# Three index tiles converted by ScalarE between its affine halves, in place of GpSimd

## Chip, core and metric

The kernel runs on one core of a Trainium2 chip. The metric is device time in microseconds of one execution. The core's engines are TensorE (PE, with its weight loads as PEld), VectorE (DVE), ScalarE (ACT), GpSimd (POOL) and SyncE (SP, which here only issues DMAs). Each works through its own queue in order; semaphores order them among each other.

## What is computed

One adaLN block in float32 on x of shape (2, 2048, 512): a normed projection with rope, relu, tanh and group norm ("attention" in the code), added to x, then a feed-forward part whose weights are given as indices into a table of 16 values.

```python
h = _layernorm(x) * (1 + ca) + sa
x = x + ga * _L0_attn_ref(h, ...)          # group_norm(tanh(relu(rope(h @ W_Q)) + hh_b))
h = _layernorm(x) * (1 + cb) + sb
w = lut[idx]                               # gate_idx, up_idx (1376 x 512), down_idx (512 x 1376)
h = silu(h @ w_gate.T) * (h @ w_up.T)
x = x + gb * (h @ w_down.T)
```

## The kernel before

The feed-forward weights have to be built from the indices, 33 tiles ("chunks", w = 0 to 32) of 128 x 512. The first 22 (SUMMED) are built as sums, while the attention of batch 0 runs and just behind it; the other 11 are built by selection during the first feed-forward pass. A summed tile w goes through five hands:

1. SP loads its indices (int32, 128 x 1024) into `idx_sum[w % 2]` (`load_idx`, L258), two DMAs of 256 KB, once tile w-2 has been converted.
2. Someone converts them to float16 with a shift added, into `idx16[w % 2]` (`half_idx`). This needs the masks of tile w-2 to be done, as they read that buffer, and the load. ScalarE has a `half_idx` (L554) and GpSimd has one (L421). Tiles 0 to 16 are ScalarE's, tiles 17 to 21 GpSimd's. ScalarE counts on the semaphore `idx16_ready`, GpSimd on `idx16_late`.
3. VectorE makes 8 masks, 128 x 1024 in float16, with `is_equal` (`masks`, `entry_mask`, L834), once the sum of tile w-2 has been taken.
4. TensorE sums them over 16 matmuls of 128 x 512 into two PSUM banks (`sum_chunk`, L1152), once the masks of w are there and tile w-2 has been evicted from these banks.
5. ScalarE evicts the result in four instructions of 64 x 512 into `w_all` (`summed_out`, L562).

The stretch that matters follows the last attention block of batch 0. Blocks 0 and 1 of the feed-forward input have to be normed, transposed and split at the same time. For each, VectorE computes statistics (the masks of 15 and 16 are interleaved with them), ScalarE norms (`norm`, L500), TensorE transposes (`transpose_x`, L1118, in two halves), ScalarE applies the affine step from PSUM into `h32` (L510) and makes the high part in float16 (L517), and GpSimd subtracts it to make the low part (`split_lo`, L427). `affine` runs in halves (k = 0, 1 and k = 2, 3), each two L510 and two L517. Its L510 for k of 2 and more waits for the low part of k-1. The transposes of block 1's first half wait for all of block 0's affine results, those of its second half for block 1's first affine results.

The order is written out by hand in each engine's program, with w = AHEAD * NB = 16:

- GpSimd: convert 17, 18; low parts of block 0; convert 19, 20; low parts of block 1, first half; convert 21; low parts of block 1, second half.
- ScalarE: norm block 0, evict 15, affine block 0 first half, norm block 1, evict 16, affine block 0 second half, evict 17, affine block 1 first half, evict 18, affine block 1 second half, evict 19, 20, 21.
- TensorE: sum 15, transposes, sum 16, transposes, sum 17, transposes, sum 18, transposes, sums 19, 20, 21. Then it waits for all 22 tiles and begins the gate/up matmuls (`gate_up`, L1163).
- VectorE: statistics with masks 15, statistics with masks 16, masks 17 to 21, then two gate rows and the first bit mask for tile 22 (`low_bit`, L840).

Of the kernel before, what the change touches and what calls it, by code (L numbers as in the profile page):

```python
# [41 lines left out]
NB = T // BLK  # L42
# [13 lines left out]
AHEAD = 4  # L56
SUMMED = AHEAD * NB + 6
# [33 lines left out]
def reach(eng, sem, value):  # L91

    if not isinstance(value, int) or value > 0:
        eng.wait_ge(sem, value)


def build(nc, x, wq, hh_b, gn_w, gn_b, lut, idx, c_t, wmod, cos, sin, out):
# [6 lines left out]
    with ExitStack() as ctx:  # L104
        def sb(name, shape, dt):
            return ctx.enter_context(nc.sbuf_tensor(name, shape, dt))
# [15 lines left out]
        h2 = [sb(f"h2_{h}", [P, S, K, BLK], F16) for h in range(2)]  # L122
# [35 lines left out]
        def bank(i):  # L158
            return ps[:, i * BLK:(i + 1) * BLK]
# [66 lines left out]

        ACT_IDX = AHEAD * NB + 1
        LN_A = [0, 1, 2, 3, 8, 9, 10, 11]  # L230
        LN_B = [4, 5, 6, 7, 12, 13, 14, 15]
        R_A = [0, 1, 2, 3, 6, 7, 8, 9]
# [4 lines left out]
        def _(sp):  # L237
# [12 lines left out]
            def load_idx(w, par):  # L250

                if isinstance(w, int) and w < SUMMED:
                    if w - 1 <= ACT_IDX:
                        reach(sp, idx16_ready, w - 1)
                    else:
                        sp.wait_ge(idx16_late, w - 1 - ACT_IDX)
                    for d in range(2):
                        sp.dma_start(idx_sum[par][d * HALF:(d + 1) * HALF],  # L258
                                     idx[w].rearrange("(h p) n -> p h n", h=2)).then_inc(idx_in[par], 16)
                else:  # L260
                    reach(sp, idx_used, w - 1 - SUMMED)
                    sp.dma_start(idx_sel[par], idx[w] if isinstance(w, int) else
                                 idx[bass.ds(w, 1)].squeeze(0)).then_inc(idx_in[par], 16)
# [24 lines left out]
            load_mod(CA)  # L288
            load_x(x_toks[0, 0], 0)
            load_idx(0, 0)  # L290
            load_idx(1, 1)
            load_mod(GA)
            sp.dma_start(cosT[:], cos).then_inc(rope_in, 16)
# [4 lines left out]
            for w in range(2, AHEAD):  # L298
                load_idx(w, w % 2)
# [32 lines left out]
            sp.wait_ge(x2_rest, 16 * (K - 2))  # L332

            sp.wait_ge(lo_ready, K * (LN_B[1] + 1))
            sp.wait_ge(idx16_late, SUMMED - ACT_IDX)
            for w in (SUMMED, SUMMED + 1):
                load_idx(w, w % 2)
            with sp.Fori(SUMMED // 2 + 1, NCH // 2) as i:
# [61 lines left out]
        def _(pool):  # L400
# [16 lines left out]
            def half_idx(w, par):  # L417

                reach(pool, onehot_ready, w - 1)
                pool.wait_ge(idx_in[par], (w - par) * 16 + 32)  # L420
                nc.gpsimd.tensor_scalar(idx16[par], idx_sum[par], shift[:], None, ALU.add).then_inc(idx16_late, 1)  # L421

            def split_lo(m, hi, lo, halves=(0, 1)):

                for k in (2 * h + i for h in halves for i in range(2)):
                    pool.wait_ge(hi_ready, K * m + k + 1)
                    nc.gpsimd.tensor_tensor(lo[:, k], h32[:, k % 2], hi[:, k], ALU.subtract).then_inc(lo_ready, 1)  # L427
# [29 lines left out]
            w = AHEAD * NB  # L457
            half_idx(w + 1, 1)
            half_idx(w + 2, 0)
            split_lo(LN_B[0], h2[0][:, 0], h2[1][:, 0])  # L460
            half_idx(w + 3, 1)
            half_idx(w + 4, 0)
            split_lo(LN_B[1], h2[0][:, 1], h2[1][:, 1], (0,))
            half_idx(w + 5, 1)
            split_lo(LN_B[1], h2[0][:, 1], h2[1][:, 1], (1,))

            pool.wait_ge(gt_ready, K * NB)
            pool.wait_ge(x2_rest, 16 * (K - 2))
# [1 line left out]
            w = SUMMED  # L470
# [23 lines left out]
        def _(act):  # L494
            def norm(m, x_=xa):

                ls = ln_sb[:, m % 2]
                act.wait_ge(ln_stats, m + 1)
                for a in range(A):
                    ins = nc.scalar.activation(x_[:, a], x_[:, a], ACT.Identity,  # L500
                                               bias=ls[:, 3, a:a + 1], scale=ls[:, 2, a:a + 1])
                ins.then_inc(xn_ready, 1)

            def affine(m, scale, shift, b, dest, dest_free, banks=TB, halves=(0, 1)):

                for k2 in (2 * h for h in halves):
                    for k in (k2, k2 + 1):
                        act.wait_ge(xt_ready, K * m + k + 1)
                        reach(act, lo_ready, K * m + max(k - 1, 0))
                        nc.scalar.activation(h32[:, k % 2], bank(banks[k % len(banks)]), ACT.Identity,  # L510
                                             bias=vec[:, shift, k, b:b + 1], scale=vec[:, scale, k, b:b + 1]) \
                          .then_inc(h32_ready, 1)
                    for k in (k2, k2 + 1):
                        act.wait_ge(h32_ready, K * m + k + 1)
                        if k == 0:
                            dest_free()
                        nc.scalar.activation(dest[:, k], h32[:, k % 2], ACT.Copy).then_inc(hi_ready, 1)  # L517
# [38 lines left out]
            def summed_out(w, par):  # L556

                act.wait_ge(w_sum, w + 1)
                for half in range(2):
                    rows = slice(half * HALF, (half + 1) * HALF)  # L560
                    for h in range(2):
                        ins = nc.scalar.activation(W[h][rows, bass.ds(w * BLK, BLK)],  # L562
                                                   bank(GU[2 * par + half])[h * HALF:(h + 1) * HALF], ACT.Copy)
                ins.then_inc(w_built, 1)
# [61 lines left out]
            w = AHEAD * NB  # L626
# [4 lines left out]
            affine(LN_B[0], CB, SB, 0, h2[0][:, 0], lambda: None, halves=(0,))  # L631
            act.wait_ge(x2_next, 16)
            norm(LN_B[1], xb)
            summed_out(w, 0)
            affine(LN_B[0], CB, SB, 0, h2[0][:, 0], lambda: None, halves=(1,))
            summed_out(w + 1, 1)
            affine(LN_B[1], CB, SB, 0, h2[0][:, 1], lambda: None, halves=(0,))
            summed_out(w + 2, 0)
            affine(LN_B[1], CB, SB, 0, h2[0][:, 1], lambda: None, halves=(1,))
            for i in range(3, 6):  # L640
# [7 lines left out]
            w = SUMMED + 1  # L648
# [67 lines left out]
        def _(dve):  # L716
# [103 lines left out]
            def masks(w, par):  # L820

                masks_free(w)
                for v_ in range(V):
                    entry_mask(par, v_)

            def masks_free(w):
                reach(dve, w_sum, w - 1)
                if w < ACT_IDX:
                    dve.wait_ge(idx16_ready, w + 1)
                else:  # L830
                    dve.wait_ge(idx16_late, w + 1 - ACT_IDX)

            def entry_mask(par, v_):
                ins = v.tensor_scalar(onehot[par][:, v_], idx16[par], float(v_), None, ALU.is_equal)  # L834
# [158 lines left out]
            def attn_block(q, half, last):  # L993
                w = AHEAD * q
                masks(w + 1, 1)
                rope_relu(q, q, 0); rope_relu(q, q, 1); center(q, 0); rope_relu(q, q, 2); center(q, 1)
                if not last:
                    stats(q + 1)
                rope_relu(q, q, 3)
                sum_squares(q, 0); center(q, 2); sum_squares(q, 1); center(q, 3)  # L1000
                if not last:
                    masks(w + 2, 0)
                sum_squares(q, 2); sum_squares(q, 3)
                if last:
                    group_scale(q, 0)
                    masks(w + 2, 0)
                else:
                    masks_free(w + 3)
                    group_scale(q, 0, 1)
                    masks(w + 4, 0)  # L1010
                if q == NB - 2:
                    scales_of_ffn()
                if last:
                    dve.wait_ge(xt_ready, K * NB)
                    dve.wait_ge(x2_out, 16 * (NB - 1))
                residual(q, half, (xa[:, A - 1], xb[:, A - 1]) if last else ())
# [5 lines left out]
            w = AHEAD * NB  # L1022
            dve.wait_ge(x2_ready, K * NB)
            masks_free(w - 1)
            stats(LN_B[0], xa, 1)
            masks_free(w)
# [9 lines left out]
            w = SUMMED  # L1036
# [329 lines left out]
```

## Time and profile before

| | us |
|---|---|
| median of 3 runs | 1061.77 (1061.48 to 1063.47) |
| profiled execution, device time | 1063.87 |
| its span | 1061.6 |
| TensorE busy | 960.3 (90%) |
| VectorE busy | 603.0 (57%) |
| ScalarE busy | 410.0 (39%) |
| GpSimd busy | 185.2 (17%) |

All views are of one profiled execution, times in us from the start of its span. Busy time of TensorE includes matmuls in the pipeline, so 90% does not mean 90% of peak. An idle time stands with what released the engine. The granted clock is the share of TensorE's full speed (2.4 GHz) that it was given; 0.5 is 1.2 GHz.

### The profile page before, as it was taken

Reading aid. Unit: us, or ns where it says so; the run is one execution under the profiler, and the core shown is the slowest. Engines: PE = TensorE matmul, PEld = TensorE weight load, DVE = VectorE, ACT = ScalarE, POOL = GpSimd, SP = SyncE. Lnnn points to the kernel's source line nnn. Section 1 sums busy time; section 2 is a strip of 40 time slices with the busy share of each in tenths; the row PEclk is TensorE's granted clock in tenths of the full one; section 3 lists DMA queues with packets and bytes.
Section 4 is the critical chain, followed back from the end, with each engine's and each line's share of the span. In section 5 each row is a group of like instructions: output and inputs, shape, how many; then the busy total and the mean of one; then the engine's idle time right before and its main releaser. Section 6 shows DMA issues by size and latency. Waiting matters only on the chain.

```text
span 1061.6 us, 13109 instructions
## 1 busy us (share of the span) xinstructions
PE 960.3 (90%) x4480; PEld 464.8 (44%) x4480; DVE 603.0 (57%) x1384; ACT 410.0 (39%) x621; POOL 185.2 (17%) x156
## 2 busy tenths in 40 slices
PE   5869669977888988999899999999999999999998
PEld 5534326433333433444444444444444444444443
DVE  5599995997589874334887876322222432222312
ACT  2365854566554633224543532332222421222200
POOL 3111202036456540112202200110000101000000
PEclk9989887988899999999999999999999999999999
DMA  8667363531001021234235114222000112000011
GB/s 291 214 178 218 68 185 64 178 100 40 20 20 30 20 80 50 80 110 119 40 119 158 32 48 159 80 70 89 0 0 0 55 44 102 0 0 0 1 40 40
DMA packets 33740, 83.40 MB, mean 79 GB/s; under 512 B 2977, under 2 KB 2977, under 8 KB 30625
## 3 DMA queue, kind: packets, MB, share of 16 engines
q1 hardware_dynamic: 32544, 74.47, 21.4%
q0 software_dynamic: 1152, 8.39, 4.3%
q8 instruction: 22, 0.36, 0.1%
q14 instruction: 22, 0.17, 0.0%
HBM read 63.98 MB, written 18.87 MB: 78 GB/s over the span
## 4 chain that ended last, share of the span: by engine, by line
PE 68%; DVE 17%; issue 6%; ACT 5%; DMA 1%; SPq 1%; POOL 1%; DVEq 0%; ACTq 0%; POOLq 0%
PE ps L1163 27%; PE ps L1197 22%; PE ps L1130 7%; PE ps L1152 4%; DVE hid L834 3%; PE ps L1118 2%; DVE R L856 2%; PE ps L1175 2%; PE ps L1210 2%; DMA w_all<-wmod_dram 1%; DVE hd L865 1%; ACT R L571 1%; DVE st L750 1%; ACT w_all L562 1%; PE ps L1142 1%
## 5 line engine op out<-in xcount | busy, mean ns | idle before, releaser
L1163 PE MATMUL ps<-h,w_all 128*128 128x512 f16 x1920 | 424.7, 383 | 18.8 <-DVE hd L865 16.3
L1163 PEld LDWEIGHTS ps<-h,w_all 128*128 (+1 forms) x1920 | 188.5, 99 | 252.3 <-issue 19.5
L1197 PE MATMUL ps<-w_all,hid 128*128 128x512 f16 x1056 | 231.1, 381 | 4.7 <-DVE w_all L1047 4.7
L1197 PEld LDWEIGHTS ps<-w_all,hid 128*128 128x128 f16 x1056 | 103.6, 98 | 129.5 <-DVE w_all L1047 5.2
L865 DVE SCALAR_TENSOR_TENSOR hd<-ps,col,sg 128x512 f32<-128x512 f32 x80 | 59.9, 748 | 149.5 <-ACT sg L532 149.5
L532 ACT ACTIVATE sg<-ps,col 128x512 f32<-128x512 f32 x80 | 54.6, 682 | 181.8 <-PE ps L1163 181.1
L890 DVE SCALAR_TENSOR_TENSOR hd<-ps,col,gbB 128x512 f32<-128x512 f32 x32 | 24.0, 751 | 148.4 <-PE ps L1197 148.1
L1152 PE MATMUL ps<-hid,w_all 128*128 128x512 f16 x352 | 90.1, 419 | 12.9 <-DVE hid L834 12.9
L547 ACT ACTIVATE hid<-hd 128x512 f16<-128x512 f32 (+1 forms) x88 | 55.0, 628 | 113.0 <-DVE hd L865 99.7
L1130 PE MATMUL ps<-WQ,work 128*128 128x512 f16 x384 | 89.1, 394 | 4.0 <-DVE col L980 3.1
L427 POOL TENSOR_TENSOR h<-h,h 128x512 f16<-128x512 f32 x32 | 37.3, 1186 | 306.5 <-ACT h L517 306.5
L500 ACT ACTIVATE xa<-xa,ln_sb 128x512 f32<-128x512 f32 x60 | 43.9, 802 | 111.4 <-DVE ln_sb L760 111.4
L834 DVE TENSOR_SCALAR hid<-hid 128x1024 f16<-128x1024 f16 x176 | 77.5, 497 | 7.3 <-POOL hid L421 5.7
L427 POOL TENSOR_TENSOR work<-h,work 128x512 f16<-128x512 f32 x32 | 41.0, 1300 | 227.9 <-ACT work L517 227.9
L883 DVE TENSOR_TENSOR hid<-hd,hid 128x512 f32 (+1 forms) x66 | 45.3, 691 | 51.5 <-ACT hid L547 51.5
L510 ACT ACTIVATE h<-ps,vec 128x512 f32<-128x512 f32 x64 | 48.0, 775 | 53.1 <-PE ps L1118 35.2
L1118 PE MATMUL ps<-ident,xa 128*128 128x128 f32 x240 | 36.0, 301 | 32.2 <-ACT h L510 26.9
L1152 PEld LDWEIGHTS ps<-hid,w_all 128*128 128x128 f16 x352 | 37.3, 107 | 62.4 <-issue 15.5
L562 ACT ACTIVATE w_all<-ps 64x512 f16<-64x512 f32 x88 | 51.9, 590 | 31.6 <-PE ps L1152 30.6
L1130 PEld LDWEIGHTS ps<-WQ,work 128*128 128x128 f16 x384 | 38.4, 101 | 53.0 <-issue 12.3
L1118 PEld LDWEIGHTS ps<-ident,xa 128*128 128x128 f32 x240 | 30.4, 155 | 39.1 <-ACT h L510 30.1
L1210 PE MATMUL ps<-cT,w_all 128*128 128x2 f32 x160 | 30.3, 326 | 11.0 <-DMA w_all<-wmod_dram 11.0
(112 smaller groups left out, 840.6 us busy)
## 6 DMA issues: line engine op xcount, KB each, us to landing
R<-x_dram SPq DMA_DIRECT2D x16, 1024.0 KB, 6.9
xa<-x_dram SPq DMA_DIRECT2D x14, 1024.0 KB, 6.2
hid<-idx_dram SPq DMA_DIRECT2D x44, 256.0 KB, 6.9
R<-bias_dram POOLq DMA_DIRECT2D x8, 1024.0 KB, 8.4
out_dram<-R SPq DMA_DIRECT2D x32, 256.0 KB, 2.2
x_dram<-R SPq DMA_DIRECT2D x7, 1024.0 KB, 5.0
w_all<-wmod_dram SPq DMA_DIRECT2D x6, 1024.0 KB, 15.2
h<-idx_dram SPq DMA_DIRECT2D x11, 256.0 KB, 2.6
```

What stands on the lines that cost most here:

```text
L427: nc.gpsimd.tensor_tensor(lo[:, k], h32[:, k % 2], hi[:, k], ALU.subtract).then_inc(lo_ready, 1)
L532: nc.scalar.activation(sg[:, s], bank(GU[2 * s]), ACT.Silu, scale=c_is).then_inc(silu_ready, 1)
L547: nc.scalar.activation(hid[0][:, bass.ds((j * S + s) * BLK, BLK)], hd[:, s], ACT.Copy) \
L562: ins = nc.scalar.activation(W[h][rows, bass.ds(w * BLK, BLK)], bank(GU[2 * par + half])[h * HALF:(h + 1) * HALF], ACT.Copy)
L834: ins = v.tensor_scalar(onehot[par][:, v_], idx16[par], float(v_), None, ALU.is_equal)
L865: v.scalar_tensor_tensor(hd[:, s], bank(GU[2 * s + 1]), c_kappa, sg[:, s], ALU.mult, ALU.mult) \
L1118: ins = nc.tensor.transpose(bank(banks[k % len(banks)])[:, a * P:(a + 1) * P], x_[:, a, k * P:(k + 1) * P], ident[:])
L1130: ins = nc.tensor.matmul(bank(QY[a % 2]), hq[hp][:, k, a * P:(a + 1) * P], WQ[wp][:, k], start=(k == 0 and i == 0), stop=(k == K - 1 and i ...
L1152: ins = nc.tensor.matmul(bank(GU[2 * par + half]), diag[:, v_], onehot[par][:, v_, half], start=v_ == 0, stop=v_ == V - 1)
L1163: ins = nc.tensor.matmul(bank(GU[2 * s + t]), W[wp][:, bass.ds(at, P)], h2[hp][:, s, k], start=(k == 0 and i == 0), stop=(k == K - 1 and i ...
L1197: ins = nc.tensor.matmul(bank(QY[par]), hid[hp][:, bass.ds(at, P)], W[wp][:, w_at:w_at + BLK], start=(j == 0 and i == 0), stop=(j == J - 1 ...
L1210: ins = nc.tensor.matmul(bank(to)[:, at:at + BATCH], mod_w[s][:, k, kb * P:(kb + 1) * P], cT[:, k], start=k == 0, stop=k == K - 1)
```

## The change

Tiles 17 and 18 stay with GpSimd. Tiles 19, 20 and 21 go to ScalarE, each ahead of the eviction that follows an affine step or the norm: 19 ahead of evicting 16, 20 ahead of evicting 17, 21 ahead of evicting 18. GpSimd makes the low parts of block 1 in one call. The semaphore waits of SP and VectorE on a converted tile are put into a helper, since ScalarE's count now has a gap of two tiles.

```diff
-        ACT_IDX = AHEAD * NB + 1
+        POOL_IDX = (AHEAD * NB + 1, AHEAD * NB + 2)
+
+        def idx_converted(eng, w):
+
+            if w in POOL_IDX:
+                eng.wait_ge(idx16_late, POOL_IDX.index(w) + 1)
+            else:
+                reach(eng, idx16_ready, w + 1 - (len(POOL_IDX) if w > POOL_IDX[-1] else 0))
+
@@ load_idx, SP
-                    if w - 1 <= ACT_IDX:
-                        reach(sp, idx16_ready, w - 1)
-                    else:
-                        sp.wait_ge(idx16_late, w - 1 - ACT_IDX)
+                    if w > 1:
+                        idx_converted(sp, w - 2)
@@ SP, ahead of the loads of the selected tiles
-            sp.wait_ge(idx16_late, SUMMED - ACT_IDX)
+            sp.wait_ge(idx16_ready, SUMMED - len(POOL_IDX))
@@ GpSimd
             half_idx(w + 1, 1)
             half_idx(w + 2, 0)
             split_lo(LN_B[0], h2[0][:, 0], h2[1][:, 0])
-            half_idx(w + 3, 1)
-            half_idx(w + 4, 0)
-            split_lo(LN_B[1], h2[0][:, 1], h2[1][:, 1], (0,))
-            half_idx(w + 5, 1)
-            split_lo(LN_B[1], h2[0][:, 1], h2[1][:, 1], (1,))
+            split_lo(LN_B[1], h2[0][:, 1], h2[1][:, 1])
@@ ScalarE
             norm(LN_B[1], xb)
+            half_idx(w + 3, 1)
             summed_out(w, 0)
             affine(LN_B[0], CB, SB, 0, h2[0][:, 0], lambda: None, halves=(1,))
+            half_idx(w + 4, 0)
             summed_out(w + 1, 1)
             affine(LN_B[1], CB, SB, 0, h2[0][:, 1], lambda: None, halves=(0,))
+            half_idx(w + 5, 1)
             summed_out(w + 2, 0)
             affine(LN_B[1], CB, SB, 0, h2[0][:, 1], lambda: None, halves=(1,))
@@ masks_free, VectorE
-                if w < ACT_IDX:
-                    dve.wait_ge(idx16_ready, w + 1)
-                else:
-                    dve.wait_ge(idx16_late, w + 1 - ACT_IDX)
+                idx_converted(dve, w)
```

## Rows read from the trace of the kernel before

**Rows 1.** Page, part 1: busy time, share of the span, instructions.

```profile
PE 960.3 (90%) x4480; PEld 464.8 (44%) x4480; DVE 603.0 (57%) x1384; ACT 410.0 (39%) x621; POOL 185.2 (17%) x156
```

**Rows 2.** Chain that ended last, by time, 234 to 245: start, us, what.

```profile
239.81 1.16 POOL h L427
240.96 2.83 POOL hid L421
...
243.89 1.26 DVE hid L834
```

**Rows 3.** Who waited for whom, VectorE, 205 to 285: us in total, times, longest.

```profile
DVE hid L834 <- POOL hid L421: 5.7, 1, 5.7
```

**Rows 4.** Timeline of GpSimd: start, us, instructions, [idle before <- releaser].

```profile
228.92 3.03 POOL L421 TENSOR_SCALAR hid<-hid,shift 128x1024 f16<-128x1024 int32 x1 [4.75 <-DVE hid L834]
...
238.69 2.27 POOL L427 TENSOR_TENSOR h<-h,h 128x512 f16<-128x512 f32 x2 [4.15 <-ACT h L517]
240.94 5.77 POOL L421 TENSOR_SCALAR hid<-hid,shift 128x1024 f16<-128x1024 int32 x2
246.68 2.60 POOL L427 TENSOR_TENSOR h<-h,h 128x512 f16<-128x512 f32 x2
250.34 3.31 POOL L421 TENSOR_SCALAR hid<-hid,shift 128x1024 f16<-128x1024 int32 x1 [1.05 <-DVE hid L834]
```

**Rows 5.** Timeline of TensorE's matmuls, same columns; L1152 is a tile's sum.

```profile
221.26 5.31 PE L1152 MATMUL ps<-hid,w_all 128*128 128x512 f16 x16 [3.40 <-DVE hid L834]
...
228.88 3.63 PE L1152 MATMUL ps<-hid,w_all 128*128 128x512 f16 x16 [1.44 <-DVE hid L834]
...
235.55 3.63 PE L1152 MATMUL ps<-hid,w_all 128*128 128x512 f16 x16 [2.16 <-DVE hid L834]
...
250.29 13.35 PE L1152 MATMUL ps<-hid,w_all 128*128 128x512 f16 x48 [5.92 <-DVE hid L834]
266.13 17.32 PE L1163 MATMUL ps<-h,w_all 128*128 128x512 f16 x72 [2.49 <-ACT w_all L562]
```

**Rows 6.** Windows: busy us per engine, granted clock (PEclk column), DMA share, GB/s.

```profile
221.50:225.00 3.50, 3.50 (x10) 1.29 (x9) 3.42 (x8) 2.45 (x4) 2.67 (x1) 0.52 0.01 2
...
250.25:255.80 5.55, 5.50 (x14) 1.95 (x15) 5.55 (x8) 0.94 (x2) 5.46 (x3) 0.50 0.01 3
...
266.10:269.40 3.30, 3.27 (x8) 1.19 (x9) 0.00 (x0) 0.00 (x0) 0.46 (x1) 0.50 0.00 0
```

**Rows 7.** Timeline of ScalarE, 234 to 266 us.

```profile
234.23 2.39 ACT L562 ACTIVATE w_all<-ps 64x512 f16<-64x512 f32 x4
236.65 1.45 ACT L510 ACTIVATE h<-ps,vec 128x512 f32<-128x512 f32 x2
...
239.21 2.40 ACT L562 ACTIVATE w_all<-ps 64x512 f16<-64x512 f32 x4
241.63 1.45 ACT L510 ACTIVATE h<-ps,vec 128x512 f32<-128x512 f32 x2
...
244.01 2.39 ACT L562 ACTIVATE w_all<-ps 64x512 f16<-64x512 f32 x4
...
263.68 2.40 ACT L562 ACTIVATE w_all<-ps 64x512 f16<-64x512 f32 x4 [1.05 <-PE ps L1152]
```

**Rows 8.** ScalarE's conversions in the whole trace, ns min/median/max.

```profile
L554 ACT ACTIVATE hid<-hid,shift x17: 1132/1147/1150, 19.9 to 211.2; 128x1024 f16<-128x1024 int32 x17
```

**Rows 9.** DMA issues of SP: tile 20; issues of 224 to 254, us to landing.

```profile
231.97 1.25 SPq L258 DMA_DIRECT2D hid<-idx_dram  x2
...
hid<-idx_dram SPq DMA_DIRECT2D x6, 256.0 KB, 3.7
```

**Rows 10.** Timeline of VectorE: masks (L834) undisturbed, masks 19 to 21, first bit.

```profile
208.45 2.76 DVE L834 TENSOR_SCALAR hid<-hid 128x1024 f16<-128x1024 f16 x8
...
243.89 15.53 DVE L834 TENSOR_SCALAR hid<-hid 128x1024 f16<-128x1024 f16 x24 [5.72 <-POOL hid L421]
...
264.35 0.43 DVE L840 TENSOR_SCALAR sq<-h 128x512 int32<-128x512 int32 x1
```

## Prediction, on record before the change was run

> **What bounds the kernel now.** I read four views, from coarse to fine. The page's engine shares come first: TensorE is busy for 960.3 us of a span of 1061.6 us [rows 1], so what is to be won lies in stretches where TensorE stands, and a stretch that grows shorter moves everything behind it. The change touches one such stretch, the passage from the attention of the first batch to its feed-forward part, some 221 to 266 us. Next comes the chain of the work that ended last, in order of time. The reader is to see that around 240 us it goes through GpSimd's last low part of block 0 (L427), then through a conversion of 2.83 us by GpSimd (L421), and from there into VectorE's masks [rows 2]. The list of who waited for whom says the same from VectorE's side: the masks waited once, 5.7 us, for that conversion [rows 3]. The timelines of the engines then give the cause. GpSimd's queue is in order: conversion 18 from 228.92 us, the low parts of block 0's second half from 238.69, conversions 19 and 20 from 240.94 (5.77 us), two low parts from 246.68, conversion 21 from 250.34 [rows 4]. Conversion 19 has its data and a free buffer long before 240.94; it stands behind low parts whose input ScalarE makes late. TensorE pays: it stands 5.92 us before 250.29, and sum 19 then runs at a granted clock of 0.50, that is 1.2 GHz [rows 5, 6]. After that TensorE does sums 19, 20 and 21 in one go of 13.35 us, ScalarE evicts the last one (2.40 us from 263.68), and the first gate/up matmul starts at 266.13 [rows 5, 7]. That start is the mark that I move; all that follows hangs on it.
>
> **What the change does, part by part.** Removed from GpSimd: conversions 19, 20 and 21. One took 2.83 to 3.31 us [rows 2, 4]. Conversions 17 and 18 stay, so up to the masks of 17 nothing moves: they end when sum 17 can start, at 235.55 [rows 5].
>
> Added on ScalarE: three conversions. It made the first 17 at 1.132 to 1.150 us each [rows 8], the same operation on the same shape, so I take 1.15, and the bounds differ by too little to matter. All three lie in ScalarE's queue ahead of evictions that TensorE waits for, so their cost counts in full wherever ScalarE is the pace. They also add waits. Conversion 19 waits for the masks of 17, as its buffer holds tile 17. ScalarE comes to it at 234.2, where eviction 16 begins now, right behind the norm of block 1 [rows 7], and the masks end at 235.5: 1.3 us in which the eviction of 16, the second half of block 0 and all that is queued behind stand. It has no cover. Conversion 20 waits for the masks of 18 and for the load of tile 20. That load was issued at 231.97 and 232.6, a load lands after 3.7 us, so about 236.4 [rows 9]; ScalarE needs it at about 241.7. No wait. Conversion 21 waits for the masks of 19 and for tile 21, whose load SP now issues after conversion 19, at 236.7 instead of 243.8, landing at 241; needed at 247.6. No wait. SP's queue is thus ahead of before in each step.
>
> Now the walk along ScalarE from 235.55. One eviction with its issue gap is 2.42 us (234.23 to 236.65). One affine half is 2.56 us (236.65 to 239.21) or 2.38 (241.63 to 244.01); I take 2.47 [rows 7]. Conversion 19 ends at 236.7, eviction 16 at 239.1, block 0's second half at 241.6, conversion 20 at 242.7, eviction 17 at 245.1, block 1's first half at 247.6, conversion 21 at 248.8, eviction 18 at 251.2, block 1's second half at 253.7, eviction 19 at 256.1. As a sum: 235.55 + 3 x 1.15 + 4 x 2.42 + 3 x 2.47 = 256.1. Sum 21 may start only then, as eviction 19 frees its banks. It takes 3.63 us at the full clock (16 matmuls from 235.55) [rows 5]: 259.8 with the handover. Its eviction of 2.42 us ends at 262.2, and the first gate/up matmul starts at about 262.3. Against 266.13 that is 3.8 us earlier. Successive ScalarE instructions overlap a little at their ends, which would make a conversion worth 1.07 and not 1.15 us; then it is 4.1. I take 4.0.
>
> Does anything else come later than ScalarE? The masks of 19 start when sum 17 is done and frees their buffer, 239.2. Eight masks take 2.76 us undisturbed [rows 10]. With two low parts of GpSimd beside them they take longer: the 24 masks from 243.89, beside conversions and low parts of GpSimd, took 15.53 us, 5.2 per tile [rows 10]. Bounds for the masks of 19: done at 242 to 244.4. Sum 18 now stands behind block 1's first transposes, which wait for block 0's last affine result (two L510 after 239.1, 1.45 us, so 240.5 [rows 7]); with 0.9 us for the transposes it runs from about 241.5 to 245.2. The second transposes of block 1 wait for affine results at about 245.9 and 246.6 (245.1 and half or all of 1.45 us), so sum 19 starts at about 247.1 instead of 250.29, with its masks ready 3 us earlier, and ends at 250.8 if the clock is full. Eviction 19 would take it from 253.7: slack 2.9 us. The masks of 20 run from 245.3, those of 21 from 250.8, and end by 256 at the upper bound of 5.2 us: just in time for sum 21 at 256.1. Sum 20 runs from 251.3 to 254.9, and its eviction fits before 259.8. The last two low parts of block 1 follow its high parts at about 253.7 and take 1.3 us each (2.60 for two [rows 4]), so they end by 256.3, with 6 us of cover. VectorE's gate rows and the first bit mask, 5.4 us behind the last masks (259.42 to 264.78) [rows 10], end by about 261.5 at the latest: cover of nearly 1 us, and the bit mask is not needed before the first chunk is built.
>
> So the stall on GpSimd goes (5.7 us), and what is late next is ScalarE: 3.45 us of conversions and 1.3 us of wait are the price, and the full clock in sum 19 gives part of it back. Profiled execution: 1063.87 us for a span of 1061.6, so 1059.9 for one like it. The profiled execution is 2.1 us above the median of the three runs, 1061.77 us, and I put the forecast on the median: 1061.77 - 4.0 = 1057.8 us.
>
> **A rule against the change.** The rows show that TensorE, after standing 3.40, 5.92 and 2.49 us, ran its next matmuls at 0.50 to 0.52 of full clock, and that after 1.44 and 2.16 us it did not [rows 5, 6]. The Trainium skill, "Perfetto Trace Analysis", section "Matmul Optimizations", asks for matmuls back to back in batches, as the engine's power follows its use. Now sums 19 to 21 are one batch of 48; after the change they are split by gaps of about 1.3, 0.7, 0.5 and 1.2 us. By the rows these gaps are too short to cost a clock, and my sum stands. By that section of the Trainium skill the batch should not be broken; what it would give if the gaps did cost the clock is worked out from rows in rival (b).
>
> **The rivals.**
> (a) The forecast: ScalarE sets the pace and the sums run at 2.4 GHz: 3.8 to 4.1 us less. The first gate/up matmuls run 3.3 us at 1.2 GHz now, after a pause of 2.49 us [rows 5, 6]. The pause stays, but how much of the slow stretch falls on them may shift: none of it would save 1.6 us more, a stretch twice as long cost 1.7 more. So 1056.1 to 1059.6. Chance 0.68.
> (b) Slower: the clock. A sum at 1.2 GHz takes about 7.0 us (14 began in 5.50 us, or 8 in 3.27, so 0.41 to 0.43 each [rows 6], and I take the upper end) instead of 3.6. A slow sum 19 alone ends at 254.1, which costs 0.4; a slow sum 21 alone costs 3.4, a gain of 0.6 us in all. With sums 20 and 21 both slow they run from 251.3 to 265.3, and the gate/up part starts at 267.8, 1.7 us later than now: 1063.5; with 19, 20 and 21 slow at 270.7, or 1066.3. The point from which it turns is that the last two sums are both slow. For it: the gaps; against it: gaps up to 2.16 us that cost nothing. Chance 0.07.
> (c) The time does not move beyond measurement: sum 21 alone slow (0.6 us less), or the earlier start is eaten in the feed-forward part, where VectorE builds eleven more tiles in step with TensorE and a different position of the slow clock stretches can cost 2 to 3 us. About 1061. Chance 0.13.
> (d) More than forecast: ScalarE's wait for the masks of 17 shrinks, and no slow stretch falls on the first gate/up matmuls: 4.4 + 1.6 = 6 us, and less in later stretches of slow clock: 1055.5. Chance 0.12.
> That the change does nothing at all, because GpSimd's conversion only seems to be waited for, is part of (c): the masks started 0.1 us after it ended [rows 2], which speaks against it.
>
> **How the numbers follow.** The likeliest is (a), 1057.8 us. The range takes (a) and (d), and the upper end goes some way into (c): 1055.3 to 1061.0. Left out are (b) and a part of (c). A measurement of this kernel can tell about 0.2%, 2.1 us, from no change. Faster by more: (a), (d) and a small part of (c), 0.82. Within 0.2%: 0.11. Slower: 0.07.
>
> **What would show it.** In the changed profile: the mask line no longer has a wait for GpSimd; L421's count falls from 5 to 2 and ScalarE's conversion line has 20; ScalarE has a wait of about 1.3 us before conversion 19, starting it near 235.5; the masks of 19 start near 239.2; sum 19 starts near 247 at a granted clock of 1.0; sum 21 is released by ScalarE's eviction of 19 near 256; first gate/up matmul near 262.3. It is wrong if that last mark is not 3.5 to 4.5 us earlier, or if it is and the span behind it has grown; the stretch from that mark to the end is 795.5 us now.

## The result, and the profile after

The changed kernel takes 1058.40 us in the median of 6 runs (1057.99 to 1061.73), the one before 1061.88 us in 6 runs (1061.47 to 1063.47). The ratio is 0.9964, with a 95% interval of 0.9948 to 0.9981. The forecast was 1057.8 us. Two later comparisons with more runs gave 0.9983 (0.9970 to 0.9997) and 0.9974 (0.9961 to 0.9988), so the gain is real, and the three medians put it at 0.2 to 0.4%. A section below tells why it scatters so much.

The profiled execution took 1058.06 us for a span of 1056.3. Its busy times, part 1 of the page, answer to [rows 1]:

```profile
PE 956.3 (91%) x4480; PEld 463.0 (44%) x4480; DVE 599.6 (57%) x1384; ACT 412.9 (39%) x624; POOL 177.8 (17%) x153
```

Three instructions went from GpSimd to ScalarE. GpSimd lost 7.4 us of work, ScalarE gained 2.9.

The span is 5.3 us shorter, but not all of that belongs to the change. Sum 17 starts at 233.39 us, 2.16 earlier than at 235.55, and nothing ahead of it is changed. The granted clock explains it. These are the windows of 205 to 219 us, before and then after (busy us of PE, PEld, DVE, ACT, POOL, then granted clock, DMA share and GB/s):

```profile
205.00:219.00 14.00, 10.36 (x40) 5.33 (x38) 13.06 (x33) 2.24 (x3) 0.00 (x0) 0.88 0.36 112
```

```profile
205.00:219.00 14.00, 7.68 (x37) 3.74 (x35) 13.77 (x40) 3.52 (x5) 0.00 (x0) 1.00 0.35 114
```

In the execution before, a stretch of 1.2 GHz fell among the transposes there; in this one it did not. That accounts for some 0.6 us. The other 1.5 had gathered earlier, in code that is the same too: the two sums that start at 194.40 us in the execution before start at 192.89 here. I therefore measure from the start of sum 17 to the start of the first gate/up matmul and call that the passage. It is 30.58 us before and 26.15 us after, 4.43 less. The stretch from there to the end went from 795.5 us to 796.8. Not all of the 4.43 is the conversions' either: before, sum 19 ran at 1.2 GHz [rows 6]. An estimate from the rows: at the full clock sum 21 would have started when its masks ended, at 259.4 us instead of 260.0, so the passage before would be some 30.0 us.

The timeline of TensorE's matmuls after answers to [rows 5] (start, us, line, tiles, count, idle time before and what ended it):

```profile
233.39 5.31 PE L1154 MATMUL ps<-hid,w_all 128*128 128x512 f16 x16 [2.17 <-DVE hid L836]
...
239.41 3.62 PE L1154 MATMUL ps<-hid,w_all 128*128 128x512 f16 x16
...
244.66 3.62 PE L1154 MATMUL ps<-hid,w_all 128*128 128x512 f16 x16
248.63 3.61 PE L1154 MATMUL ps<-hid,w_all 128*128 128x512 f16 x16 [0.35 <-ACT w_all L564]
253.43 3.61 PE L1154 MATMUL ps<-hid,w_all 128*128 128x512 f16 x16 [1.19 <-ACT w_all L564]
259.54 10.71 PE L1165 MATMUL ps<-h,w_all 128*128 128x512 f16 x41 [2.50 <-ACT w_all L564]
```

The stand of 5.92 us is gone. The sums that stood 48 matmuls in a row now come apart, and what releases sums 20 and 21 is ScalarE's eviction (L564), no longer VectorE's masks. ScalarE's timeline answers to [rows 7]; L556 is its conversion:

```profile
233.37 1.15 ACT L556 ACTIVATE hid<-hid,shift 128x1024 f16<-128x1024 int32 x1 [1.19 <-DVE hid L836]
234.42 2.38 ACT L564 ACTIVATE w_all<-ps 64x512 f16<-64x512 f32 x4
236.83 1.45 ACT L512 ACTIVATE h<-ps,vec 128x512 f32<-128x512 f32 x2
...
239.21 1.14 ACT L556 ACTIVATE hid<-hid,shift 128x1024 f16<-128x1024 int32 x1
240.25 2.39 ACT L564 ACTIVATE w_all<-ps 64x512 f16<-64x512 f32 x4
242.67 1.45 ACT L512 ACTIVATE h<-ps,vec 128x512 f32<-128x512 f32 x2
...
245.05 1.14 ACT L556 ACTIVATE hid<-hid,shift 128x1024 f16<-128x1024 int32 x1
...
250.89 4.82 ACT L564 ACTIVATE w_all<-ps 64x512 f16<-64x512 f32 x8
```

After its wait of 1.19 us, ScalarE has work without a gap until 255.7. GpSimd and VectorE answer to [rows 4, 10]:

```profile
238.88 2.60 POOL L433 TENSOR_TENSOR h<-h,h 128x512 f16<-128x512 f32 x2 [6.50 <-ACT h L519]
244.72 3.53 POOL L433 TENSOR_TENSOR h<-h,h 128x512 f16<-128x512 f32 x2 [3.24 <-ACT h L519]
```

```profile
238.74 7.38 DVE L836 TENSOR_SCALAR hid<-hid 128x1024 f16<-128x1024 f16 x16 [2.72 <-PE ps L1154]
248.32 2.77 DVE L836 TENSOR_SCALAR hid<-hid 128x1024 f16<-128x1024 f16 x8 [2.20 <-PE ps L1154]
```

The masks now wait for TensorE and for nobody else. Two tiles took 7.38 us and the third 2.77, where three tiles took 15.53 before [rows 10].

### The profile page after: what moved, and what is told of

It reads as the page before. It is cut to its first block, busy times and chain, and to the rows that moved or that the text cites. A ratio compares the mean times of both kernels' runs of the same rounds, so it can differ in the third digit from the quotient of the medians.

```text
span 1056.3 us, 13109 instructions
## 1 busy us (share of the span) xinstructions
PE 956.3 (91%) x4480; PEld 463.0 (44%) x4480; DVE 599.6 (57%) x1384; ACT 412.9 (39%) x624; POOL 177.8 (17%) x153
## 4 chain that ended last, share of the span: by engine, by line
PE 67%; DVE 17%; ACT 6%; issue 6%; DMA 1%; SPq 1%; POOL 0%; DVEq 0%; ACTq 0%
PE ps L1165 28%; PE ps L1199 22%; PE ps L1132 7%; DVE hid L836 3%; PE ps L1154 2%; PE ps L1120 2%; DVE R L858 2%; PE ps L1177 2%; PE ps L1212 2%; ACT R L573 2%; ACT w_all L564 2%; DVE st L755 1%; DMA w_all<-wmod_dram 1%; DVE hd L867 1%; ACT h L512 1%
## 5 line engine op out<-in xcount | busy, mean ns | idle before, releaser
L1154 PE MATMUL ps<-hid,w_all 128*128 128x512 f16 x352 | 87.2, 408 | 9.1 <-DVE hid L836 7.5
L836 DVE TENSOR_SCALAR hid<-hid 128x1024 f16<-128x1024 f16 x176 | 73.4, 474 | 5.3 <-PE ps L1154 5.2
L564 ACT ACTIVATE w_all<-ps 64x512 f16<-64x512 f32 x88 | 52.0, 591 | 23.1 <-PE ps L1154 22.1
```

Source lines behind the costliest of these rows:

```text
L1154: ins = nc.tensor.matmul(bank(GU[2 * par + half]), diag[:, v_], onehot[par][:, v_, half], start=v_ == 0, stop=v_ == V - 1)
```

## The experiments

The edits are shortened to the lines that matter, without line numbers; each is against the changed kernel unless it says otherwise. Every kernel was timed beside the kernel before on the same chip. The medians come from four such groups, so read each against its own kernel before: 1061.88 us for the first run, 1062.18 for "changed, again", "only tile 19", "order changed" and "converts twice", 1063.64 for "late conversions", "third time" and "both moves, again", 1062.03 for the rest. The passage is read from one profiled execution of each.

| kernel | passage, us | from there to the end, us | median, us | ratio to before (95%) |
|---|---|---|---|---|
| before | 30.58 | 795.5 | 1061.88 | |
| changed | 26.15 | 796.8 | 1058.40 | 0.9964 (0.9948 to 0.9981) |
| changed, again | 26.15 | 800.0 | 1060.92 | 0.9983 (0.9970 to 0.9997) |
| changed, third time | 26.13 | 799.8 | 1060.81 | 0.9974 (0.9961 to 0.9988) |
| only tile 19 on ScalarE | 28.75 | 794.1 | 1060.74 | 0.9983 (0.9966 to 1.0000) |
| before, GpSimd's order changed | 28.39 | 794.3 | 1060.27 | 0.9981 (0.9970 to 0.9993) |
| ScalarE converts twice | 29.25 | 794.0 | 1061.22 | 0.9991 (0.9978 to 1.0004) |
| GpSimd converts for nobody | 31.96 | 798.0 | 1060.47 | 0.9973 (0.9959 to 0.9987) |
| late conversions on ScalarE | 27.91 | 798.3 | 1061.24 | 0.9983 (0.9972 to 0.9995) |
| conversion 19 behind eviction 16 | 24.96 | 794.2 | 1055.80 | 0.9928 (0.9904 to 0.9953) |
| 19 on GpSimd, eviction 19 early | 25.21 | 794.0 | 1056.38 | 0.9930 (0.9906 to 0.9953) |
| both moves on ScalarE | 23.65 | 795.6 | 1054.93 | 0.9922 (0.9898 to 0.9946) |
| both moves, again | 23.63 | 795.7 | 1054.40 | 0.9921 (0.9908 to 0.9934) |

**The changed kernel again.** No edit.

> The changed kernel itself, as the base for the others. I call passage the time from the start of sum 17 to the start of the first gate/up matmul: 30.58 us in the profile of before (235.55 to 266.13), 26.15 in that of after (233.39 to 259.54). Theory: GpSimd's conversion 19, stuck behind low parts, set the pace before; ScalarE sets it after. Expected: passage 26.0 to 26.3 us, time 3.3 to 4.4 us below before. If the difference of 3.5 us came from where the slow clock stretches fell, it would not repeat here.

The passage came out at 26.15 us a second time, to the hundredth, and at 26.13 a third. The time did not repeat: the median is 1.3 us below the one before, where 3.3 to 4.4 were expected, and this profiled execution took 3.4 us more than the first, 3.2 of them behind the passage. So the passage is what experiments of this size are read by.

**ScalarE converts twice.**

```diff
             def half_idx(w, par):          # ScalarE
                 reach(act, onehot_ready, w - 1)
                 act.wait_ge(idx_in[par], (w - par) * 16 + 32)
+                if w > AHEAD * NB:
+                    nc.scalar.activation(sg[:, par].bitcast(F16), idx_sum[par]..., ACT.Identity, bias=shift[:])
```

> The changed kernel, and each of ScalarE's three late conversions is made twice, first into a tile that nobody reads. Theory (ScalarE is the pace of the passage): each adds its 1.07 us in full, passage 29.3 to 29.6 us, time 3.2 us above the changed kernel, about level with before. Rival (ScalarE has slack and the gain is limited by VectorE's masks or by TensorE): passage within 0.5 us of 26.15.

The passage is 29.25 us, 3.10 more. Three extra conversions at 1.04 us from start to start, as ScalarE's timeline here shows, make 3.12:

```profile
240.55 1.14 ACT L557 ACTIVATE sg<-hid,shift 128x1024 f16<-128x1024 int32 x1
241.59 1.14 ACT L559 ACTIVATE hid<-hid,shift 128x1024 f16<-128x1024 int32 x1
242.63 2.39 ACT L567 ACTIVATE w_all<-ps 64x512 f16<-64x512 f32 x4
```

ScalarE is the pace of the passage after the change, with no slack. The median rose by 0.3 us only, not by the 3.2 expected; in the two profiles the stretch behind differs by more than that, 794.0 us against 800.0.

**Only tile 19 on ScalarE.** Tiles 20 and 21 stay with GpSimd, in their old places.

```diff
-        POOL_IDX = (AHEAD * NB + 1, AHEAD * NB + 2)
+        POOL_IDX = tuple(AHEAD * NB + i for i in (1, 2, 4, 5))
```

> Only tile 19 goes to ScalarE; 20 and 21 stay with GpSimd where they were before. Theory (the place of conversion 19 in GpSimd's queue): walking the queues with the durations of before, the passage comes to about 27.1 us, so most of the gain is there with one tile of three: 3 to 3.5 us below before. Rival (three conversions on a slow engine, each worth a third of the gain, by their length or by what they cost VectorE's masks beside them): passage about 29.1, 1.2 to 1.5 us below before.

Passage 28.75 us, 1.8 less than before. The rival, at 29.1, is nearer than the theory, at 27.1. The chain that ended last shows why (start, us, what):

```profile
238.45 6.15 DVE hid L838 x8
244.60 0.14 issue
244.74 5.79 DVE hid L838 x7
250.53 0.14 issue
250.67 1.37 DVE hid L838
```

Conversion 19 is in time, and yet VectorE's masks are the chain: 6.4 us for those of 19 (238.45 to 244.82) and 7.3 for those of 20 (244.74 to 252.04), for a tile that needs 2.76 undisturbed [rows 10]. Two things blur this run. Sum 17 took 5.30 us, as a stretch of 1.2 GHz fell on it, and so let the masks of 19 start 1.7 us late. And conversion 20, behind two low parts of GpSimd, ended at 244.54, only 0.2 us before the masks of 20 began, so they could have begun little sooner: its place in the queue still counts here. I estimate 28.0 us or more at the full clock (from the 2.83 to 3.37 us that a conversion takes).

**Before, with GpSimd's order changed.**

```diff
-            split_lo(LN_B[0], h2[0][:, 0], h2[1][:, 0])
+            split_lo(LN_B[0], h2[0][:, 0], h2[1][:, 0], (0,))
             half_idx(w + 3, 1)
+            split_lo(LN_B[0], h2[0][:, 0], h2[1][:, 0], (1,))
             half_idx(w + 4, 0)
```

> The kernel before, with one line of GpSimd's order changed: conversion 19 stands between the two halves of block 0's low parts. No work for ScalarE, GpSimd still converts five tiles at 2.9 us each. Theory (place in the queue): conversion 19 runs from 235.5 to 238.4 in the time of before, masks 19 start when sum 17 ends; passage about 24.6 us, some 6 us below before and 1.5 below the changed kernel, since ScalarE is spared its wait and three conversions. Rival (the engine's speed, 2.9 against 1.15 us): no gain, within 1 us of before.

Passage 28.39 us, 2.2 less than before instead of 6. The masks never wait for a conversion here, they run without a pause, and they are still the pace. VectorE's timeline, then GpSimd's:

```profile
229.74 27.01 DVE L835 TENSOR_SCALAR hid<-hid 128x1024 f16<-128x1024 f16 x40
```

```profile
235.36 3.31 POOL L421 TENSOR_SCALAR hid<-hid,shift 128x1024 f16<-128x1024 int32 x1 [1.05 <-DVE hid L835]
238.64 2.61 POOL L427 TENSOR_TENSOR h<-h,h 128x512 f16<-128x512 f32 x2
241.63 3.31 POOL L421 TENSOR_SCALAR hid<-hid,shift 128x1024 f16<-128x1024 int32 x1 [0.38 <-DVE hid L835]
```

From one conversion to the next are 6.27 us, which is also the distance from sum 17 to sum 18 and on to 19 (235.31, 241.58, 247.86). A single mask, read from three narrow stretches of VectorE's timeline, takes 0.41 us unstalled (the first one, although the conversion from 235.36 us is running), 1.25 where a conversion stalls it and 1.37 beside a low part:

```profile
235.52 0.41 DVE L835 TENSOR_SCALAR hid<-hid 128x1024 f16<-128x1024 f16 x1
...
235.85 1.25 DVE L835 TENSOR_SCALAR hid<-hid 128x1024 f16<-128x1024 f16 x1
...
238.87 1.37 DVE L835 TENSOR_SCALAR hid<-hid 128x1024 f16<-128x1024 f16 x1
```

A conversion stalls two masks by 0.84 us each, each of the two low parts one mask by 0.96. With the 2.76 us of eight undisturbed masks that adds up to 6.36, near the 6.27 measured. No other release is involved: conversion 19 was done at 238.67, 2.9 us before its masks began at 241.58.

**GpSimd converts for nobody.** ScalarE converts 19 to 21 as in the change, and GpSimd works on data that nobody waits for, 3.36 us for each of the three instructions.

```diff
+            spare = [sg[:, 0], sg[:, 1], part(work, 6)]
+            def spare_idx(i):
+                nc.gpsimd.tensor_scalar(spare[i].bitcast(F16)..., gaB[:], shift[:], None, ALU.add)
             split_lo(LN_B[0], h2[0][:, 0], h2[1][:, 0])
-            split_lo(LN_B[1], h2[0][:, 1], h2[1][:, 1])
+            spare_idx(0)
+            spare_idx(1)
+            split_lo(LN_B[1], h2[0][:, 1], h2[1][:, 1], (0,))
+            spare_idx(2)
+            split_lo(LN_B[1], h2[0][:, 1], h2[1][:, 1], (1,))
```

> The changed kernel, and GpSimd still does three conversions of the same shape at the old places of its queue, but from a float32 table into tiles that nobody reads, so nobody waits for them. It tells the two parts of the change apart: ScalarE's conversions coming in time, and GpSimd's being gone. Theory now (formed on the two runs with a GpSimd conversion beside each tile's masks, in which a tile's masks took 5.9 to 6.3 us and were the chain): the work on GpSimd slows VectorE's masks even where nobody waits for it. Passage 27.5 to 28.8 us against 26.15. Rival (only the place in the queue counts, as the prediction had it): passage 26.1 to 26.7.

Passage 31.96 us: no gain is left in this execution, and 1.4 us are on top. Not all of it is GpSimd's doing. 1.5 us are a stretch of 1.2 GHz in sum 21, which took 5.16 us instead of 3.6 (its row is in the last section). Another such stretch fell on sum 17, which took 5.31 us and let the masks of 19 start 1.7 us later than at the full clock. In the changed kernel that falls into slack; here the chain that ended last goes through it. So at the full clock the passage would be 28.7 to 30.4 us, an estimate that takes between 0 and 1.7 us off for sum 17. VectorE's masks:

```profile
238.73 18.89 DVE L846 TENSOR_SCALAR hid<-hid 128x1024 f16<-128x1024 f16 x24 [2.73 <-PE ps L1164]
```

18.89 us for three tiles, 6.3 each, with ScalarE's conversions all in time. Sum 21 is released by these masks, which end at 257.6 us; ScalarE had evicted 19 by 255.0. It did stand 1.5 us for the low parts of block 1, which the two conversions in a row hold up, but that is not on the chain. The rival, which was the prediction's own cause and gives 26.1 to 26.7 us, falls, by at least 2.0 us even at the full clock. The profiled execution, at 1065.33 us, was the longest of this kernel's 13. Their median is 1.6 us below before, about as far as the changed kernel's in its second comparison, so the total does not show the loss; what shows it is one profile's passage and mask times.

**Late conversions on ScalarE.**

```diff
-            half_idx(w + 3, 1)
             summed_out(w, 0)
             affine(LN_B[0], CB, SB, 0, h2[0][:, 0], lambda: None, halves=(1,))
-            half_idx(w + 4, 0)
             summed_out(w + 1, 1)
+            half_idx(w + 3, 1)
+            half_idx(w + 4, 0)
```

> The changed kernel with ScalarE's conversions 19 and 20 moved behind the eviction of 17. Conversion 19 then ends some 8.3 us after the start of sum 17, as late as GpSimd's did in the kernel before (243.79 against 235.55), but GpSimd is free. This is the missing corner: late, and GpSimd relieved. Theory now (GpSimd's work beside the masks set the pace, not the lateness of conversion 19): ScalarE stays the pace and its wait is gone, so the passage is 25.0 to 25.6 us, shorter than the changed kernel's 26.15. Rival (the theory of the prediction: conversion 19 stuck in a queue is what cost): 2 to 4 us more than the changed kernel, 28 to 30.

Passage 27.91 us, a little below the rival's 28 to 30 and above the theory's 25.0 to 25.6. ScalarE's timeline:

```profile
238.53 2.40 ACT L564 ACTIVATE w_all<-ps 64x512 f16<-64x512 f32 x4 [1.71 <-PE ps L1154]
240.95 2.19 ACT L556 ACTIVATE hid<-hid,shift 128x1024 f16<-128x1024 int32 x2
...
246.66 1.15 ACT L556 ACTIVATE hid<-hid,shift 128x1024 f16<-128x1024 int32 x1 [1.00 <-DMA hid<-idx_dram]
```

Two waits, without which it would be 25.2 us, make up the difference: 1.71 us for sum 17, which ran 5.26 us as a stretch of 1.2 GHz fell on it, and 1.00 for the load of tile 21, which SP issues only after conversion 19. Conversion 19 ended 8.9 us after the start of sum 17, later even than before (8.2), and the passage is still 2.7 us shorter than before. VectorE's timeline shows where:

```profile
242.20 5.46 DVE L836 TENSOR_SCALAR hid<-hid 128x1024 f16<-128x1024 f16 x16 [6.35 <-ACT hid L556]
```

The masks of 19 begin 9.0 us after sum 17, later than before (8.3), but are done in under 3 us instead of 6.4, so that sum 19 starts 11.9 us after sum 17 instead of 14.7. Lateness costs something (the load), and less than GpSimd's company.

**Conversion 19 behind the eviction of 16.**

```diff
-            half_idx(w + 3, 1)
             summed_out(w, 0)
+            half_idx(w + 3, 1)
```

> The changed kernel with conversion 19 behind the eviction of 16 instead of ahead of it. ScalarE's wait of about 1.2 us for the masks of 17 is then filled. Theory (ScalarE is the pace, its wait counts in full, and tile 19 is not needed before sum 17 is done): passage 24.9 to 25.1 us, 1.2 below the changed kernel. Rival (tile 19 must be early): passage 26.15 or more.

Passage 24.96 us, as expected. The eviction fills ScalarE's wait for the masks of 17.

**Both moves on ScalarE.** The same edit, and:

```diff
+            summed_out(w + 3, 1)
             affine(LN_B[1], CB, SB, 0, h2[0][:, 1], lambda: None, halves=(1,))
-            for i in range(3, 6):
+            for i in range(4, 6):
                 summed_out(w + i, i % 2)
```

> The changed kernel with two moves on ScalarE: conversion 19 behind the eviction of 16, and the eviction of 19 ahead of block 1's second affine half. GpSimd converts only 17 and 18. Theory: sum 21 waits for the eviction of 19, not for the affine half, so the passage comes to 23.7 to 24.1 us, 2.2 below the changed kernel and 6.6 below before. Rival (masks or low parts set the pace by then): not below 24.9.

Passage 23.65 us, just under the 23.7 to 24.1 expected. Sums 20 and 21 now run without a gap. A second comparison:

> The kernel with both moves on ScalarE once more (conversion 19 behind the eviction of 16, eviction of 19 ahead of block 1's second affine half). Passage 23.65 us; 2.5 us below the changed kernel in time, if the stretch behind does not take it back, and some 7 below before.

Passage 23.63, ratio 0.9921 (0.9908 to 0.9934), 1054.40 us against 1060.81 for the changed kernel beside it. This version beats both kernels, by 6.4 us the changed one and by 7 to 9 the one before. Only 2.5 us of that lie in the passage. The two profiled executions are 9.3 us apart: 2.7 ahead of the passage, 2.5 in it and 4.1 behind it (795.7 us against 799.8). The code ahead and behind is the same, and the mean granted clock was 0.967 against 0.960. TensorE's timeline:

```profile
246.32 7.07 PE L1155 MATMUL ps<-hid,w_all 128*128 128x512 f16 x32 [0.34 <-ACT w_all L564]
255.88 1.46 PE L1166 MATMUL ps<-h,w_all 128*128 128x512 f16 x3 [2.49 <-ACT w_all L564]
```

**Tile 19 on GpSimd, between the halves of block 0's low parts; eviction of 19 early.** POOL_IDX holds 17, 18 and 19, and ScalarE has the early eviction of the kernel above.

> Tile 19 back on GpSimd, between the halves of block 0's low parts; 20 and 21 on ScalarE as in the change; and ScalarE evicts 19 ahead of block 1's second affine half, since sum 21 waits for that eviction. If ScalarE is the pace and nothing else: passage 23.3 us. If GpSimd's work beside the masks of 18 and 19 counts as well: 24 to 25.

Passage 25.21 us, a little over the 24 to 25 expected if GpSimd's work counts, and 1.6 more than with all three on ScalarE. ScalarE does one conversion less, but stands 2.65 us for the masks of 18, which a conversion and two low parts of GpSimd slow down:

```profile
241.60 1.15 ACT L559 ACTIVATE hid<-hid,shift 128x1024 f16<-128x1024 int32 x1 [2.65 <-DVE hid L839]
```

The third run of the changed kernel was made beside the best one:

> The changed kernel once more, beside the next one. Passage 26.15 us; the time anywhere from 1058 to 1063.5 in a single execution, with the granted clock.

```profile
234.98 3.63 PE L1154 MATMUL ps<-hid,w_all 128*128 128x512 f16 x16 [2.16 <-DVE hid L836]
```

Sum 17 ran at the full clock here, where it took 5.31 and 5.24 us in the first two profiles of this kernel. The passage is the same to 0.02 us, so ScalarE's walk has room for that stretch.

## Why the prediction was right, and where not

**The walk along ScalarE held.** The prediction put the passage at 30.58 - 4.0 = 26.6 us; it is 26.15, and the signs that it named for the wait, the counts, the clock of sum 19 and the release of sum 21 all came. Its terms, measured: the wait 1.19 us (1.3 expected), three conversions at 1.04 us from start to start (1.15 taken, 1.07 named as the overlap's value), evictions 2.42 (2.42), affine halves 2.38 (2.47 taken from 2.56 and 2.38). Sum 21 starts 20.0 us after sum 17 (20.5), and the first gate/up matmul 6.1 us after that (6.2). The experiment that converts twice shows that each conversion on ScalarE counts in full.

**The marks of the other engines, counted from the start of sum 17.** Sum 18 starts 6.0 us after it (6.0 expected), sum 19 11.3 (11.5), sum 20 15.2 (15.7), the masks of 21 end after 17.7 (20.4 or sooner). The masks of 19 started late, 5.3 us after it instead of 3.6, as sum 17 ran at 1.2 GHz for most of its 5.31 us. Slack took it up, as the third run shows.

**Its own sign of being wrong.** It called itself wrong if the first gate/up matmul did not come 3.5 to 4.5 us earlier, or if the span behind it had grown. The matmul came at 259.54 instead of 266.13 us, 6.6 earlier, as 2.2 us of another clock ahead of the passage are in it; counted from sum 17 it came 4.43 earlier, inside. The span behind it grew, from 795.5 to 796.8, 800.0 and 799.8 us. By these two signs the time did not come about as forecast, although the passage did.

**The cause was half of it.** The step of its reasoning that failed is the one that gave the stall to the place of conversion 19 in GpSimd's queue alone. The list of waits puts 5.7 us on that conversion [rows 3], and that wait did go. But with conversion 19 in time and GpSimd as busy as before, the passage is 28.39 us where the conversion stays on GpSimd, 28.75 with 19 alone on ScalarE, and 31.96 (28.7 or more at the full clock) with all three on ScalarE and GpSimd's work for nobody. With GpSimd relieved it is 26.15, and 27.91 (26.2 without the slow sum 17) even where conversion 19 comes later than before. VectorE's masks would have been late next, at 6.0 to 6.3 us a tile. About half of the gain of 4.43 us hangs on GpSimd being relieved: the change of order alone brought 2.2. The row that told it stood in the prediction, the 24 masks in 15.53 us, 5.2 per tile [rows 10]. It was used as an upper bound on a side path and not read as the price of the company; it also contains masks that ran after GpSimd was done, so it was too low for a tile with a conversion beside it.

A GpSimd instruction and a mask hold each other up. A mask of 0.41 us takes 1.37 beside a low part, as long as one low part. GpSimd can be the one that waits, too: its two low parts from 244.72 us after the change took 3.53 us instead of 2.60, the first alone 2.41, so it stood for longer than one mask takes. Beside a conversion, 3.31 us of it stall only two masks, at 1.25 us each, and the others pass at full speed: a conversion costs the masks 1.7 us, not 3.3. Why two is open.

The Trainium skill states a mechanism for this, in "SBUF — State Buffer", section "SBUF: two separate sides": VectorE in a two-port mode and GpSimd share a port pair as an exclusive lock; the instruction that starts first gets it for its whole length, and the other fully blocks. The traces do not name the mode that the masks run in. Beside the low parts they agree with it, by the 1.37 us; beside a conversion they differ, as its 3.31 us should then have held the masks up for longer than 1.7, and the measurement decides.

**The clock.** Sum 19 ran at full clock, as expected. The rival with slow sums did not come: gaps of 0.35 to 1.19 us between the sums cost nothing, and the granted clock was 1.00 from 236.8 to 259.5 us. But the prediction's reading of [rows 5, 6], that gaps up to 2.16 us cost no clock, did not hold. Sum 17 comes after a gap of 2.16 or 2.17 us in every profile; it took 3.63 us before and 5.31 after the change, at a granted clock of 0.50. The length of the gap alone does not tell. What was mis-sized is what the slow stretches do behind the passage. The prediction allowed 1.6 us less and 1.7 more on the first gate/up matmuls, and 2 to 3 us in the part that builds the last tiles. Measured behind the passage are 794.0 to 800.0 us, for code that is the same in all these kernels. Two executions of the changed kernel with an equal passage, first the profile of 1058.06 us and then the one of 1061.41, in the same window:

```profile
286.00:300.00 14.00, 11.20 (x46) 4.87 (x47) 12.13 (x23) 6.78 (x11) 7.90 (x6) 0.88 0.05 19
```

```profile
286.00:300.00 14.00, 11.16 (x39) 4.43 (x40) 12.17 (x23) 5.16 (x9) 7.87 (x6) 0.76 0.07 19
```

TensorE gets 39 matmuls through instead of 46, at a granted clock of 0.76 instead of 0.88. The same happens at 330 and at 374 us in the second. Single executions of the changed kernel went from 1057.85 to 1063.65 us, and those at a mean clock of 0.961 or more took 1057.85 to 1060.19, those at 0.960 took 1060.14 to 1063.65. With such a spread a passage 4.4 us shorter can show as 3.5 us once and as 1.3 the next. In all three comparisons the gain in time stayed below that in the passage; why the changed kernel should meet more slow stretches behind it than the one before is open, and wasn't tried.

**The number.** 1058.40 us lies 0.6 from the forecast and inside the range. That it is so near is partly luck: it came out of 0.43 us more in the passage than forecast, 1.3 us or more given back behind it, and an earlier part that drew another clock. The later medians, 1060.92 and 1060.81 us, lie just inside the upper end of 1061.0, and against their own kernel before the gain was 1.3 and 2.8 us instead of 4.0.

## What to carry to other kernels

Where GpSimd and VectorE work at the same time, price each GpSimd instruction by what it costs VectorE as well as by who waits for it: the list of waits names only the last releaser, and taking that wait away can leave VectorE's slowed instructions as the next bound. Once an engine is the pace, look at the order in its queue: two moves of one line each gained 2.5 us in the passage here, more than half of what the change itself gained. And for a change of a few us in a kernel whose executions spread by 5.8 us, compare a marked stretch between two instructions, not the total.

## What the runs showed of the hardware

- One conversion of 128 x 1024 int32 to float16 on GpSimd (2.83 us alone, 3.31 to 3.38 beside masks) stalls two of VectorE's masks by 0.84 us each, where masks run in step with it ("order changed"); a low part of 128 x 512 in float32 stalls one by 0.96.
- Once VectorE runs masks back to back, a low part that arrives behind them can wait itself: 2.41 us after the change and 3.46 with the late conversions, against a median of 1.16.
- A gap of 2.63 or 2.64 us on TensorE was followed by a full-clock sum of 3.63 us once and by a slow one of 5.16 us the next time, in the same kernel:

```profile
251.42 3.63 PE L1164 MATMUL ps<-hid,w_all 128*128 128x512 f16 x16 [2.63 <-DVE hid L846]
257.68 5.16 PE L1164 MATMUL ps<-hid,w_all 128*128 128x512 f16 x16 [2.64 <-DVE hid L846]
```
